# A pre-norm transformer layer: feed-forward tensors laid over attention's, 14 gate/up pairs in attention's last slots, early V chains two a slot

### Which function is being tuned?

```python
def attn(x):                       # x: (4, 8192, 1024) float32; 16 heads of 64
    Q, K, V = x @ Wq.T, x @ Wk.T, x @ Wv.T          # each (b, s, 16, 64)
    scores = einsum('bshd,bstd->bsht', Q, K) / 8    # head against head, within one row
    out = einsum('bsht,bstd->bshd', softmax(scores), V).reshape(b, s, 1024)
    return out @ Wfc.T
def ffn(x):                        # wg, wu: (3072, 1024), wd: (1024, 3072), int32 / 127
    return (silu(x @ wg.T) * (x @ wu.T)) @ wd.T
x = x + attn(layernorm(x))
x = x + ffn(layernorm(x))
```

### Which lines change?

All of attention's large tensors are now parts of one SBUF arena, and the feed-forward tensors lie over those whose use has ended; the barrier is gone, and the four PSUM tensors of the down chains and the gate and up ones are attention's. Pairs 0 to 13 of the first supertile stand in slots 120 to 133, at the end of each slot; their silu and product follow in the next slot. Pairs 0 to 6 use tanh on ACT and one more DVE operation instead of silu. The weights are loaded as their places come free. The V chains of tiles 1 to 3 stand two a slot in slots 0 to 2.

```diff
+TAIL = 120
+N_TAIL = 14
+N_TANH = 7
...
+            a_pair = ([a_stg + 4096 + 2048 * i for i in range(3)]
+                      + [a_w + 2048 * i for i in range(12)]
+                      + [a_xnT, a_xnT + 2048, a_xn, a_vn]
+                      + [a_qb, a_qb + 2048, a_kb, a_kb + 2048]
+                      + [a_xt + 2048 * 8])
...
             def v_work(n):
                 b, i = divmod(n, 8)
-                if 1 <= n <= 6:
-                    return (n + 1) // 2, (n + 1) % 2
+                if 0 <= n <= 2:
+                    return [(n + 1, 0), (n + 1, 1)]
...                                                       # SyncE
-                        if n in (3, 5, 7):
-                            store_v((n - 1) // 2)
-                            load_v((n - 1) // 2)
+                        if n in (1, 2, 3):
+                            store_v(n)
+                            load_v(n)
...
+                        if n == 100:
+                            sy.wait_ge(s_wc, 16 * 72)
+                            sy.wait_ge(s_castd, 20)
+                            load_x2(0)
+                            for h in range(3):
+                                load_pair(h)
+                        if n == TAIL:
+                            sy.wait_ge(s_qk, 128)
+                            sy.wait_ge(s_v, 64)
+                        if n == TAIL + 7:
+                            sy.wait_ge(s_t, NM)
+                            sy.wait_ge(s_vst[0], 32 * 16)
+                            sy.wait_ge(s_vst[1], 32 * 16)
+                            sy.wait_ge(s_S, 120)
+                        if TAIL <= n < TAIL + 10:
+                            load_pair(3 + 2 * (n - TAIL))
+                            load_pair(4 + 2 * (n - TAIL))
+                        if n == TAIL + 10:
+                            sy.wait_ge(s_x1s[8], 16 * 3)
+                            sy.wait_ge(s_xn2, 4 * 29)
+                            load_pair(23)
+                            sy.wait_ge(s_S, NS)
+                            for h in range(8):
+                                load_down(h)
+                        if n == TAIL + 13:
+                            sy.wait_ge(s_pv, NS)
+                            for h in range(8, 16):
+                                load_down(h)
...                                                       # TensorE, end of slot n
+                        if TAIL <= n < TAIL + N_TAIL:
+                            gate_up(n - TAIL)
...                                                       # gate_up(i)
+                        if 2 <= i < N_TANH + 2:
+                            t.wait_ge(s_gv, i - 1)
+                        elif i >= 2:
+                            t.wait_ge(s_sl, i - 1)
...                                                       # ScalarE, silu(i), at the end of slot 121 + i
+                        a.wait_ge(s_g, i + 1)
+                        if i < N_TANH:
+                            if i >= 1:
+                                a.wait_ge(s_gv, i)
+                            a.activation(th, pG[i % 2][:], AF.Tanh, bias=0.0,
+                                         scale=0.5 * DEQ).then_inc(s_sl, 1)
+                            return
...                                                       # VectorE, gated(i), at the end of slot 121 + i
+                        if i < N_TANH:
+                            v.scalar_tensor_tensor(sg[i % 2][:], th, 1.0, pG[i % 2][:],
+                                                   ALU.add, ALU.mult).then_inc(s_gv, 1)
+                            v.wait_ge(s_gv, i + 1)
+                            v.wait_ge(s_u, i + 1)
+                            v.scalar_tensor_tensor(hT[:, h * 512:(h + 1) * 512], sg[i % 2][:],
+                                                   0.5 * DEQ, pU[i % 2][:],
+                                                   ALU.mult, ALU.mult).then_inc(s_h, 1)
+                            return
...
-        barrier()
```

More of the change, by code:

```diff
@@ L56, in sems @@
             return [sem(f"{name}_{i}") for i in range(n)]
[L58 to L69, removed]
         s_iota = sem("s_iota")
@@ L109, in build_program @@
         s_wc = sem("s_wc")
+        s_gu = sems("s_gu", 24)
+        s_dw = sems("s_dw", 6)
+        s_x2l = sems("s_x2l", 2)
+        s_x1l = sems("s_x1l", 4)
+        s_g = sem("s_g")
+        s_u = sem("s_u")
+        s_sl = sem("s_sl")
+        s_gv = sem("s_gv")
+        s_h = sem("s_h")
+        s_d = sem("s_d")
+        s_y = sem("s_y")
+        s_ys = sems("s_ys", 4)
         with ExitStack() as ph:
@@ L116, in sb, with place, half, full @@
                 return e_(nc.sbuf_tensor(name, shape, dt))
[L118 to L121, removed]
+            arena = sb("arena", [128, 101120], BF16)
+            top_col = [0]
+            def place(n):
+                col = top_col[0]
+                top_col[0] += n
+                return col
+            def half(col, n, rows=128):
+                return arena[0:rows, col:col + n]
+            def full(col, n):
+                return arena[0:128, col:col + 2 * n].bitcast(F32)
+            a_w = place(24576)
+            wq = half(a_w, 8192)
+            wk = half(a_w + 8192, 8192)
+            wv = half(a_w + 16384, 8192)
+            a_wf = place(8192)
+            wf = half(a_wf, 8192)
+            a_xt = place(XBUF * 2048)
+            xt = [full(a_xt + 2048 * i, 1024) for i in range(XBUF)]
+            a_stg = place(5 * 2048)
+            stg = xt[6:10] + [full(a_stg + 2048 * i, 1024) for i in range(5)]
+            a_xnT = place(4096)
+            xnT = half(a_xnT, 4096)
+            a_qb = place(8192)
+            qb = half(a_qb, 8192, 72)
+            a_kb = place(8192)
+            kb = half(a_kb, 8192, 72)
+            a_vn = place(2048)
+            vn = [half(a_vn + 1024 * i, 1024) for i in range(2)]
+            a_xn = place(2048)
+            xn = [half(a_xn + 1024 * i, 1024) for i in range(2)]
+            a_xn2 = place(2048)
+            xn2 = [half(a_xn2 + 1024 * i, 1024) for i in range(2)]
+            a_ot = place(2048)
+            ot = [half(a_ot + 1024 * i, 1024) for i in range(2)]
+            a_vg = place(4 * VPITCH)
+            vg = half(a_vg, 4 * VPITCH)
+            a_ee = place(9 * 512)
+            ee = [half(a_ee + 512 * i, 512) for i in range(3)]
+            aa = [half(a_ee + 512 * (3 + i), 512) for i in range(3)]
+            at = [half(a_ee + 512 * (6 + i), 512) for i in range(3)]
             ident = sb("ident", [128, 128], BF16)
@@ L125, in build_program @@
             nhalf = sb("nhalf", [128, 1], F32)
[L126 to L131, removed]
-            mio = sb("mio", [72, 128], F32)
[L133 to L140, removed]
+            mio = sb("mio", [72, 128], F32)
             nm = [sb(f"nm{i}", [128, 4], F32) for i in range(4)]
@@ L152, in build_program @@
             nr1 = [sb(f"nr1_{i}", [128, 1], F32) for i in range(2)]
+            a_pair = ([a_stg + 4096 + 2048 * i for i in range(3)]
[3 more added lines that the diff above has]
+                      + [a_xt + 2048 * 8])
+            wg = [half(col, 1024) for col in a_pair]
+            wu = [half(col + 1024, 1024) for col in a_pair]
+            a_down = ([a_qb + 4096 + 1024 * i for i in range(4)]
+                      + [a_kb + 4096 + 1024 * i for i in range(4)]
+                      + [a_vg + 1024 * i for i in range(4)]
+                      + [a_ee + 1024 * i for i in range(4)]
+                      + [a_wf + 1024 * i for i in range(8)])
+            wd = [half(col, 1024) for col in a_down]
+            hT = half(a_xt + 2048 * 2, 24 * 512)
+            x2T = [half(a_stg, 4096), half(a_xn2, 4096)]
+            xy = [xt[9], xt[0], xt[1], sb("xy3", [128, 1024], F32)[:]]
+            th = xy[3][:, 0:512]
+            sg = [sb(f"sg{i}", [128, 512], BF16) for i in range(2)]
             pS = [e_(nc.psum_tensor(f"pS{i}", [128, 512], F32)) for i in range(2)]
@@ L157, in build_program @@
             pP = e_(nc.psum_tensor("pP", [128, 512], F32))
-            pT = e_(nc.psum_tensor("pT", [128, 1024], BF16))
+            pTf = e_(nc.psum_tensor("pT", [128, 512], F32))
+            pT = pTf[:, :].bitcast(BF16)
+            pG = pQ
+            pU = [pV, pTf]
+            pD = [pS[0], pS[1], pO, pP]
             def cols(tensor, rows, row0, pitch, off, dims):
                 a = tensor[row0:row0 + rows, :]
-                return bass.AP(a.tensor, a.offset + off, [[pitch, rows]] + dims)
+                return bass.AP(a.tensor, a.offset + off, [[a.ap[0][0], rows]] + dims)
             def weight_chunk(k):
@@ L178, in v_work @@
                 b, i = divmod(n, 8)
-                if 1 <= n <= 6:
-                    return (n + 1) // 2, (n + 1) % 2
+                if 0 <= n <= 2:
+                    return [(n + 1, 0), (n + 1, 1)]
                 if 1 <= b <= NB - 2 and i % 2 == 0:
-                    return 2 * (b + 1) + i // 4, i // 2 % 2
-                return None
```

(147 more changed lines are left out.)

114 lines of the change are left out of this document (removed).

### What did one profiled run look like?

One profiled execution on the slowest core, in us unless ns is written; L12 is line 12 of the kernel. 1 busy time (PEld: TensorE's weight loads), 2 busy tenths in 40 slices (PEclk: granted clock), 3 DMA queues, 4 the chain that ended last, 5 costly groups with the idle time before them and its releaser, 6 DMA issues.

```text
span 1621.9 us, 25959 instructions; the slowest of 8 cores (1612.1 to 1621.9 us)
## 1 busy us (share of the span) xinstructions
PE 1538.1 (95%) x8832; PEld 817.1 (50%) x8832; DVE 617.7 (38%) x1079; ACT 569.3 (35%) x1318; POOL 397.2 (24%) x503
## 2 busy tenths in 40 slices
PE   5799999999999746999999999999999999999999
PEld 2367776776777412444444444444444444444444
DVE  4478878887887731111211211211111111211211
ACT  5588888888888621100100110110110110110110
POOL 2258877877666650000000000000000000000000
PEclk9899999999999967999999999999999999999999
DMA  9978999999543319903003003003003102102001
GB/s 272 207 135 163 177 170 169 189 164 181 135 107 84 85 65 270 301 23 107 1 14 117 1 14 117 1 14 117 0 7 101 24 1 93 38 1 80 24 1 53
DMA packets 205664, 155.01 MB, mean 96 GB/s; under 512 B 171040, under 2 KB 171040, under 8 KB 204384
## 3 DMA queue, kind: packets, MB, share of 16 engines
q1 hardware_dynamic: 202496, 132.14, 30.5%
q0 software_dynamic: 3040, 21.21, 9.3%
HBM read 115.34 MB, written 69.21 MB: 114 GB/s over the span
## 4 chain that ended last, share of the span: by engine, by line
PE 61%; DMA 0%; SPq 0%; DVE 0%; issue 0%; DVEq 0%
PE pG L776 21%; PE pU L784 20%; PE pD L799 20%; DMA wus<-d_wu 0%; SPq L729 0%; DVE xy L832 0%; SPq L743 0%; DVEq L831 0%
## 5 line engine op out<-in xcount | busy, mean ns | idle before, releaser
L813 ACT ACTIVATE sg<-pG 128x512 bf16<-128x512 f32 x192 | 114.6, 597 | 834.6 <-PE pG L776 834.6
L776 PE MATMUL pG<-x2T,wgs 128*128 128x512 bf16 x1536 | 364.5, 380 | 28.0 <-DMA wus<-d_wu 28.0
L784 PE MATMUL pU<-x2T,wus 128*128 128x512 bf16 x1536 | 363.1, 379 | 0.0
L825 DVE TENSOR_TENSOR hT<-sg,pU 128x512 bf16<-128x512 bf16 x192 | 132.0, 688 | 559.8 <-PE pU L784 528.1
L799 PE MATMUL pD<-wds,hT 128*128 128x512 bf16 x1536 | 332.8, 379 | 0.0
L776 PEld LDWEIGHTS pG<-x2T,wgs 128*128 128x128 bf16 x1536 | 150.5, 98 | 210.4 <-issue 30.1
L784 PEld LDWEIGHTS pU<-x2T,wus 128*128 128x128 bf16 x1536 | 150.4, 98 | 181.7 <-issue 0.8
L799 PEld LDWEIGHTS pD<-wds,hT 128*128 128x128 bf16 x1536 | 150.3, 98 | 181.2
L312 POOL TENSOR_SCALAR xn<-xt,mv,rs 128x256 bf16<-128x256 f32 x128 | 156.9, 1227 | 28.4 <-DMA d_xn<-xn 23.0
L585 ACT ACTIVATE ee<-pS,nm 128x128 bf16<-128x128 f32 x512 | 146.4, 368 | 46.8 <-DVE nm L679 43.0
L346 POOL TENSOR_TENSOR aa<-ee,rc 128x512 bf16<-128x512 bf16 x128 | 133.2, 1041 | 112.8 <-DVE rc L670 111.4
(11 more groups left out here) (53 smaller groups left out, 910.0 us busy)
## 6 DMA issues: line engine op xcount, KB each, us to landing
xt<-x SPq DMA_DIRECT2D x32, 512.0 KB, 9.1
d_x<-xt SPq DMA_DIRECT2D x32, 512.0 KB, 8.5
xy<-d_x SPq DMA_DIRECT2D x32, 512.0 KB, 7.3
y<-xy SPq DMA_DIRECT2D x32, 512.0 KB, 2.6
d_v<-vn SPq DMA_DIRECT2D x64, 128.0 KB, 6.8
vg<-d_v SPq DMA_DIRECT2D x32, 256.0 KB, 7.6
d_xn<-xn SPq DMA_DIRECT2D x32, 256.0 KB, 5.8
d_wg<-wg POOLq DMA_DIRECT2D x24, 256.0 KB, 7.8
```

The source lines that it names most:

```text
L776: mm = t.matmul(pG[h % 2][:], wg[:, h * 1024 + j * 128:h * 1024 + (j + 1) * 128], x2T[s % 2][:, j * 512:(j + 1) * 512], start=(j == 0), st ...
L784: mm = t.matmul(pU[h % 2][:], wu[:, h * 1024 + j * 128:h * 1024 + (j + 1) * 128], x2T[s % 2][:, j * 512:(j + 1) * 512], start=(j == 0), st ...
L813: a.activation(sg[i % 2][:], pG[i % 2][:], AF.Silu, bias=0.0, scale=DEQ).then_inc(s_sl, 1)
L825: v.tensor_mul(hT[:, h * 512:(h + 1) * 512], sg[i % 2][:], pU[i % 2][:]).then_inc(s_h, 1)
```

### What were the times without the change?

| | |
|---|---|
| Median of 3 runs | 1630.13 us (1626.57 to 1739.71) |
| Profiled execution | 1623.49 us; its span 1621.9 us on core 5, the slowest |
| PE busy | 1538.1 us (95%) |
| DVE, ACT, POOL busy | 617.7, 569.3, 397.2 us |
| One exponential (4 a slot), one sum, one transpose of a slot | 368, 678, 711 ns (mean) |
| Granted clock of the cores | 0.975 to 0.984 |
| Chain that ended last | PE pG 21%, pU 20%, pD 20% of the span |

### What was predicted before the run?

The prediction took TensorE alone as the bound from slot 120 on. From 1630 us it took 54 for pair 14's earlier start and 2 at the kernel's start: 1574 us, range 1564 to 1588 in 8 of 10.

### Faster or slower?

Change in run time: -2.6%.

The changed kernel takes 0.9736 times the time before, 95% interval 0.9717 to 0.9755: 2.6% faster. The profiled execution took 1584.09 us, its span is 1582.5 us on core 0, the slowest.

What follows compares the result with a forecast made beforehand.

Steps and rivals of the forecast that it cites:

- The seam: From slot 120's scores to pair 14: pair 14 would start at 618 us instead of 671.8, 54 us earlier.
- the front: Kernel's start, two V chains a slot: fill part of the 4.84 and 2.21 us waits, 2 us gained.
- the thin slots: Attention's last slots: TensorE busy 15.42 of 30 us (570 to 600) at clock 0.73, so can take more work.
- The sum of the seam: Slots 120 to 133: pairs 48.4, output chains 12.2, scores or values about 5; 65.6 us of TensorE work.
- 4 us of waits: Slots 120 to 133: added for passing TensorE, VectorE, ScalarE and back, with tanh and its extra VectorE operation.
- the weights would arrive in time: From slot 120: weights for pairs 3 on asked for about 15 us ahead, needing less than 328 GB/s.
- TensorE alone as the bound from slot 120 on: Slot 120 to the end: only TensorE limits; feed-forward pairs run back to back, one every 3.45 us.
- The rival: Slots 120 to 133: 3.7 us ring and 3.45 us pair don't overlap, 100 us, 1606 total; within 2%: chance 0.05.
- the thin slots and the lower clock: Slots 3 to 7, left thin by moving V chains, may lower the clock ahead of slot 8; no size given.

### Why the prediction held, and where it missed

The change lays the feed-forward tensors over attention's, drops the barrier, and puts 14 gate/up pairs into attention's last 14 slots; it also moves the V chains of tiles 1 to 3 forward, two a slot. Forecast were 1574 us, 56 less than before, in a range of 1564 to 1588. The kernel took 1584 to 1587 us, some 43 less: within the range, near its upper end. The seam came as forecast, the front came out the other way, and the range was wide enough to hold the miss.

**The main cause of the gain** is the seam between attention and feed-forward, as forecast. From slot 119's last Q/K chain to the end the mean of the cores fell from 1075.0 to 1023.7 us, 51.3 us. It has two parts. With the new layout, the early loads and no barrier, but no pair in the slots, that stage took 1047.0 us, 28.0 less. 25.2 of them are the wait for weights behind the barrier (mean of the cores, 27.97 us on the slowest), and 2.1 are the first pair behind that wait, which no longer starts at the lower clock (3.5 us instead of 5.6). The other 23.3 us are the thin slots, filled with pairs on a TensorE that kept its full clock, where it had 0.67 to 0.76 of it before (560 to 600 us).

**The sum of the seam was right to a microsecond on the slowest core.** It said 65.6 us of TensorE work from slot 120's scores to pair 14, and 4 us of waits. The trace has 69.5 us, with 3.8 us of waits in it (TensorE waiting for ScalarE's evictions, three of 0.83, 1.26 and 1.67 us). The 65.6 us were counted from rows, and so was the gain; the 4 us had no row behind their size, and that they fit so well is luck. The forecast also held that the weights would arrive in time: TensorE waits for none in these slots. The largest two waits stand where the tanh form was said to bring them, as the last tanh slots show in VectorE's and ScalarE's timeline of the changed kernel:

```profile
591.17 0.65 DVE L902 TENSOR_REDUCE nm<-pS 128x4 f32<-128x512 f32 x1
591.97 1.14 ACT L782 ACTIVATE arena<-pS,nm 128x128 bf16<-128x128 f32 x4 [3.34 <-DVE nm L902]
...
592.98 0.61 ACT L744 ACTIVATE xy<-pQ 128x512 f32<-128x512 f32 x1
...
593.84 0.69 DVE L845 SCALAR_TENSOR_TENSOR sg<-xy,pQ 128x512 bf16<-128x512 f32 x1 [2.02 <-ACT xy L744]
...
594.69 0.69 DVE L849 SCALAR_TENSOR_TENSOR arena<-sg,pV 128x512 bf16<-128x512 bf16 x1 [0.17 <-DVE sg L845]
595.30 0.68 DVE L888 TENSOR_REDUCE sm<-arena 128x4 f32<-128x512 bf16 x1
...
596.88 0.65 DVE L902 TENSOR_REDUCE nm<-pS 128x4 f32<-128x512 f32 x1
```

Maximum, exponentials, tanh, product with the gate, product with up, sum, next maximum: 5.71 us from maximum to maximum, all in one ring, and 5.6 to 5.8 us from each maximum to the next in slots 121 to 127. A TensorE slot with a pair in it has 3.9 us of work without an output chain and 5.6 us with one, 4.8 on the mean. So the ring is the slower of the two in these slots, where the prediction had TensorE alone as the bound from slot 120 on; TensorE's lead shrinks, and it first waits for the ring in slot 126. That it costs so little is because only seven slots are of this form. The rival, that a slot's ring and its pair would not overlap (1606 us), did not come about: the 14 slots took 5.0 us on the mean, not 7.2 (69.5 / 14; the longest, slot 127 with an output chain and the 1.67 us wait, 7.5). A kernel without the tanh form in these slots was not tried.

The reason for the tanh form shows as well, though what it saves was not measured: in the changed kernel's trace no load of ScalarE's function tables stands between the exponentials and the tanh, and the first silu has one of 1.28 us ahead of it. In the Trainium skill, ScalarE: Activation LUTs, section "Table sets: the hidden batching unit", exp and tanh are in one table set. The trace agrees on the pair.

**The step that failed is the front.** The prediction said that V chains two a slot would use the waits for the normed rows and for V, and counted 2 us gained. Measured, slot 8 starts 7.7 us later (100.1 against 92.4, mean of cores), and 8.0 us later when the V chains alone are moved, which makes the kernel before 0.6% slower (0.4 to 0.9%). With the V chains alone put back, the changed kernel takes 1570.8 us, 3.4% under the time before. Of the cost, 7.2 us come from a buffer: V goes out to DRAM by two buffers, which were enough as long as V tiles came 2 slots apart, but now tile 2's eviction has to wait for the store of tile 0, which was issued at 59.5 us and lets the buffer go at 71.0. TensorE waits 4.88 us, and its next chain takes 3.38 us instead of 1.89. With buffers of their own for tiles 2 and 3, and the V chains still two a slot, slot 8 starts at 92.9 and the kernel takes 1576.2 us. The prediction looked for idle time that more work could fill, and not at what the work, once earlier, would have to wait for. In the Trainium skill, DMA: Bandwidth & Descriptors, section "Anatomy of one DMA — SWDGE (gpsimd) path", a DMA's semaphore fires only once its last byte is confirmed at the target. That section is on GpSimd's path and this store went out by SyncE's queue, but the trace agrees: the two halves of the store took 10.5 us from issue to landing (median of the two), and the eviction started only when they had landed, 11.5 us after the first was issued.

The other 2.7 us, between this kernel and the one with the V chains back, are lost in slot 7, the last thin slot. With the buffers of their own it begins 1.2 us earlier than with the V chains back (85.9 against 87.1, mean of cores), and then takes 7.0 us instead of 3.1. Its output chain waits 2.7 to 3.1 us for ScalarE's eviction, which stands behind the slot's exponentials, instead of 0.8, and runs for up to 3.57 us instead of 1.89. The slots before it save nothing by being thin: scores to scores they take 3.73 us without a V chain and, at the higher clock, 3.72 with one. The prediction named the thin slots and the lower clock, and the granted clock in 80 to 100 us did fall from 0.93 to 0.66 on the slowest cores, but it gave them no price. How much of slot 7 is the clock and how much the ring was not isolated.

**What was not in the prediction at all:** slots 8 to 119 took 7.0 us more on the slowest core (459.2 against 452.2), and 3.8 us on the mean of the cores. That this comes from the change could not be shown: a second execution of the same kernel had a mean of 451.5 us, against 450.5 before. The fastest cores need 447.2 us; the others lose time where GpSimd waits for the store of the second norm's rows (38.2 us in 12 waits on the slowest core) and its scaling comes late. In the second execution a core with 5.5 us of these waits took 447.2 us, and one with 41.3 us took 461.2. With four buffers for these rows the waits nearly vanish, all cores take 447.2 to 449.2 us, and the kernel takes 1574.6 to 1576.7 us against 1580.9 to 1585.0 in the same set of runs. This gain and that of the V chains put back were not tried together.

### What carries over to other kernels?

Before work is moved earlier to fill an idle engine, follow its output too: the buffer it is evicted into, and the store that must land before the buffer is free again. When a phase boundary costs TensorE a wait and a stretch at its lower clock, filling the last thin slots with the next phase's work was worth nearly as much here as removing the wait (23 and 28 us), and TensorE's part of the sum could be read off the rows of before. A slot that goes at the pace of a ring over several engines carried a chain of 1.89 us for nothing while TensorE was at its higher clock, so taking the chain out saved nothing; at the lower clock the same slot took 5.6 us instead of 3.7.

### What did the runs show of the hardware?

- In attention's last slots without pairs TensorE, busy 12.77 of 20 us, was granted 0.59 of its clock (580 to 600 us); with a pair in each slot it was granted 1.00 from 560 to 640 us on all cores. Chains of 8 matmuls of 128x512 took 3.57 us at the lower of its two levels (1.2 GHz) and 1.89 at the higher (2.4 GHz).
- A tile's store of two times 128 KB, issued at 59.5 us, while GpSimd's four 512 KB weight loads (issued from 52.6 us on, 11.3 us to landing at the median) were under way, held its buffer for 11.5 us; in the same stretch (50 to 75 us) the median 128 KB store took 7.4 us from issue to landing.
- Cores with the same work differed by up to 14 us over 112 slots (447.2 to 461.2 us); two more buffers, so that GpSimd no longer waits for a store to land, brought that down to 2 us.
